# Graph network of four layers: 128-row transfers, single table stores, free last tiles and an unshifted spread of the plain nodes

**Profiler page.** The page is one execution under the profiler, slowest core; times in us unless marked ns, Lnnn a source line. Parts: engine busy times, 40 slices in busy tenths (PEclk is TensorE's granted clock), DMA queues, the critical chain, the costliest instruction groups (busy, mean ns, idle before and its releaser), DMA issues.

```text
span 3987.6 us, 55972 instructions
## 1 busy us (share of the span) xinstructions
PE 2356.6 (59%) x13786; PEld 2022.9 (51%) x13786; DVE 2614.1 (66%) x9665; ACT 1697.7 (43%) x4065; POOL 2624.9 (66%) x2507
## 2 busy tenths in 40 slices
PE   4787318768878727556573747557375655747400
PEld 4566216756856516456463636546364654637400
DVE  5677754544534568869686878848778786967720
ACT  0456765542446545344443435324354524434300
POOL 7877784756743217667667676766767765766767
PEclk9777659578878858677675858668576766857555
DMA  5333233222221122232323232232322323232331
GB/s 111 101 111 76 60 81 91 60 69 73 60 61 45 45 76 69 72 101 77 103 70 107 63 105 76 70 104 74 106 63 83 97 72 99 77 99 66 96 74 28
DMA packets 159137, 316.16 MB, mean 79 GB/s; under 512 B 94496, under 2 KB 99404, under 8 KB 158317
## 3 DMA queue, kind: packets, MB, share of 16 engines
q1 hardware_dynamic: 62897, 161.40, 13.5%
q0 software_dynamic: 89760, 112.73, 12.5%
q10 hardware_dynamic: 6160, 38.40, 3.4%
HBM read 146.40 MB, written 164.81 MB: 78 GB/s over the span
## 4 chain that ended last, share of the span: by engine, by line
POOL 18%; PE 12%; issue 12%; DVE 9%; DMA 7%; ACT 2%; DVEq 2%; ACTq 1%; POOLq 0%; SPq 0%
POOL MG L611 15%; PE PS L954 4%; PE PA L1039 3%; DMA LX<-in_x 3%; PE PB L973 3%; POOL out L632 3%; DMA MG<-tab,sidx 3%; PE PT L964 2%; DVE bst L1281 2%; ACT LH L659 1%; DVE LH L1582 1%; DVE TE L1299 1%; DVEq L1817 1%; DMA tab<-HD 1%; DVE LX L1477 1%
## 5 line engine op out<-in xcount | busy, mean ns | idle before, releaser
L611 POOL DMA_INDIRECT MG<-tab,sidx x2000 | 1987.4, 994 | 1165.6 <-issue 939.9
L954 PE MATMUL PS<-MG,EQ 125*125 125x96 f32 x4200 | 853.2, 339 | 882.7 <-DMA MG<-tab,sidx 762.0
L954 PEld LDWEIGHTS PS<-MG,EQ 125*125 125x125 f32 x4200 | 777.1, 253 | 966.1 <-issue 751.0
L659 ACT ACTIVATE LH<-LX,lnv 125x96 f32<-125x96 f32 x1200 | 447.2, 455 | 685.1 <-DVE lnv L1267 684.8
L973 PE MATMUL PB<-W,UT 97*125 97x96 f32 x3202 | 486.2, 302 | 152.3 <-DVE UT L1302 110.8
L973 PEld LDWEIGHTS PB<-W,UT 97*125 97x125 f32 x3202 | 453.4, 215 | 210.6 <-issue 190.3
L1281 DVE BATCH_NORM_STATS2 bst<-LX 125x6 f32<-125x96 f32 x1620 | 347.0, 250 | 126.7 <-DMA LX<-in_x 115.1
L964 PE MATMUL PT<-ident,LH 125*96 125x125 f32 x1480 | 282.9, 326 | 234.9 <-ACT LH L659 119.1
L1039 PE MATMUL PA<-HT,W 96*96 96x250 f32 x1200 | 372.0, 415 | 0.0
L810 ACT ACTIVATE UT<-PA,W 96x500 f32<-96x500 f32 x352 | 235.9, 670 | 317.3 <-PE PA L1039 211.2
L1826 DVE TENSOR_TENSOR HD<-PS,HD 125x384 f32<-125x384 f32 x400 | 221.1, 553 | 209.5 <-PE PS L954 206.0
(11 more groups left out here) (212 smaller groups left out, 4032.3 us busy)
## 6 DMA issues: line engine op xcount, KB each, us to landing
tab<-HD SPq DMA_DIRECT2D x84, 840.0 KB
MG<-tab,sidx POOLq DMA_INDIRECT x2000, 2.5
LX<-in_x ACTq DMA_DIRECT2D x20, 840.0 KB
out<-LH ACTq DMA_DIRECT2D x20, 840.0 KB
tab<-LX SPq DMA_DIRECT2D x17, 840.0 KB
tab<-HD SPq DMA_DIRECT2D x21, 672.0 KB
tab<-LH SPq DMA_DIRECT2D x14, 840.0 KB
tab<-HD SPq DMA_DIRECT2D x84, 97.5 KB
```

The costliest lines, as they stand in the source:

```text
L611: gp.indirect_dma_start(MG[:, t % SLOTS, 0:F], None, table, bass.IndirectOffsetOnAxis(sidx[:, t:t + 1], 0)).then_inc(done, 16)
L659: last = A.activation(H[:, k, :], X[:, k, :], func, bias=lnv[:, slot, 1, k:k + 1], scale=lnv[:, slot, 0, k:k + 1])
L954: last = PE.matmul(PS[unit(rnd, ch) % 2][0:P, k * F:(k + 1) * F], EQ[:, t, :], M[:, t % SLOTS, 0:F], start=True, stop=True)
```

**Timings so far.**

| | us |
|---|---|
| median of three runs | 4005.32 |
| lowest, highest | 4001.2, 4007.57 |
| profiled execution, its own time | 3989.73 |
| its span | 3987.6 |

**Computes.**

```python
h = relu(layernorm(x)); x = x + gcn(h)      # two convolutions, relu after each
h = relu(layernorm(x)); x = x + sage(h)     # two convolutions, elu between
h = relu(layernorm(x)); x = x + edge_net(h) # messages and gates from x[src] and edge_attr, gelu, learned norm
h = relu(layernorm(x)); x = x + propagate(h)

def propagate(x):                           # K = 16, ALPHA = 0.1
    h = x
    for _ in range(16):
        h_neighbors = segment_sum(norm * h[row], col, num_segments=N)
        h = 0.9 * h_neighbors + 0.1 * x
    return h
```

**Patch.** The tiles HD, XD, mrow and the index tiles get 128 partitions, with the three additional rows filled with index 0 (gathers) or an index out of bounds (scatters), so all indirect transfers move 128 rows. HD is stored to the table by one transfer of 128 rows in place of two of 112 and 13, and the semaphore counts follow. In `tiles_at` the last eight tiles (QUIET) of each step are no longer placed among the pairs' work but all at once at the next step's start; the span of the five pairs grows from 963 to 1000 of 1000 units and starts at 0 instead of 12. The third normalisation of the lanes (step 2), 20 operations a lane, goes from VectorE (`norm3`) to ScalarE. Some memsets of padding are added at the start, and the index load waits for one of them.

```diff
--- before.py
+++ after.py
@@ -23,7 +23,7 @@
 SLOTS = 20
 LO = 112
 T1 = T + 1
-SROW = P * T1
+SROW = PG * T1
 STEPS = 16
 ALPHA = 0.1
 EPS = 1e-5
@@ -54,8 +54,9 @@
         V, A, PE = nc.vector, nc.scalar, nc.tensor
 
         EQ = sb("EQ", [P, T, P])
-        XD = sb("XD", [P, T1, F])
-        HD = sb("HD", [P, T1, F])
+        XDG = sb("XDG", [PG, T1, F])
+        HDG = sb("HDG", [PG, T1, F])
+        XD, HD = XDG[0:P], HDG[0:P]
         MG = sb("MG", [PG, SLOTS, F + FE])
         M = MG[0:P]
         LX = [sb(f"LX{i}", [P, KT, F]) for i in range(2)]
@@ -68,7 +69,8 @@
         W = sb("W", [128, WCOLS])
         LNG = sb("LNG", [P, 2 * F])
         ident = sb("ident", [P, P])
-        ei = sb("ei", [P, 4, T], I32)
+        eig = sb("eig", [PG, 4, T], I32)
+        ei = eig[0:P]
         ef = sb("ef", [P, 4, T1])
         wgt = sb("wgt", [P, T])
         slot1 = sb("slot1", [P, T])
@@ -83,16 +85,17 @@
         alw = sb("alw", [P, T1])
         eqs = sb("eqs", [P, T])
         sqd = sb("sqd", [P, T1])
-        mrow = sb("mrow", [P, T1, 2])
+        mrowg = sb("mrowg", [PG, T1, 2])
+        mrow = mrowg[0:P]
         mg = mrow[:, 0:T, :]
         slotf = sb("slotf", [P, T])
         sidx = sb("sidx", [PG, T], I32)
-        didx = sb("didx", [P, T1], I32)
+        didx = sb("didx", [PG, T1], I32)
         HB = sb("HB", [T, 2, F])
         AB = sb("AB", [T, 2, T])
         LAST = sb("LAST", [P, CH, T])
         pcol = sb("pcol", [P, 1])
-        bidx = sb("bidx", [P, 1], I32)
+        bidx = sb("bidx", [PG, 1], I32)
         has_b = sb("has_b", [P, 1])
         edge = sb("edge", [P, 3, T], I32)
         ecol = sb("ecol", [T, 4], I32)
@@ -105,7 +108,7 @@
 
         def spread(b):
 
-            return XD[:].rearrange("p t f -> p (t f)")[:, b % 3 * SB * P:(b % 3 + 1) * SB * P]
+            return XD.rearrange("p t f -> p (t f)")[:, b % 3 * SB * P:(b % 3 + 1) * SB * P]
 
         PT = [ctx.enter_context(nc.psum_tensor(f"PT{i}", [128, 512], F32)) for i in range(2)]
         PA = [ctx.enter_context(nc.psum_tensor(f"PA{i}", [128, 512], F32)) for i in range(2)]
@@ -131,6 +134,7 @@
         s_bc = [sem(f"s_bc{b}") for b in range(T // SB)]
         s_eq = sem("s_eq")
         s_init = sem("s_init")
+        s_pad = sem("s_pad")
         s_zero = sem("s_zero")
         s_mapz = sem("s_mapz")
         s_deg = sem("s_deg")
@@ -406,14 +410,14 @@
         N_SLOTS = 6 * (NC + 2)
         LEAD, WORK, END, TAIL = 6, 132, 44, 18
         PAIR_V = LEAD + WORK + END + TAIL
-        STEP_V, PAUSE_V = PAIR_V * PAIRS_G // GROUP, 6
-
-        FIRST_V, SPAN_V = STEP_V // 10, STEP_V * GROUP - 3 * STEP_V // 10
+        STEP_V, PAUSE_V, QUIET = PAIR_V * PAIRS_G // GROUP, 6, 2 * CH
+
+        FIRST_V, SPAN_V = 0, STEP_V * GROUP
 
         def tiles_at(pair, v):
 
             k, f = divmod(FIRST_V + (pair * PAIR_V + v) * SPAN_V / (PAIR_V * PAIRS_G), STEP_V)
-            return min(GROUP * TICKS, int(k * TICKS + max(0, f - PAUSE_V) * TICKS // (STEP_V - PAUSE_V)))
+            return min(GROUP * TICKS, int(k * TICKS + max(0, f - PAUSE_V) * (TICKS - QUIET) // (STEP_V - PAUSE_V)))
 
         def tiles_by(pair, k):
 
@@ -424,6 +428,7 @@
             sp.dma_start(W[:], wts).then_inc(s_const, 16)
             sp.dma_start(ident[:], ident_in).then_inc(s_const, 16)
             sp.dma_start(slot1[:], place[:, 1, :]).then_inc(s_const, 16)
+            sp.wait_ge(s_pad, 1)
             sp.dma_start(ei[:], edges.rearrange("j p t -> p j t")).then_inc(s_const, 16)
             sp.dma_start(dg[:, 0:T, :], ew).then_inc(s_const, 16)
             sp.dma_start(LNG[:], lnp.partition_broadcast(P)).then_inc(s_const, 16)
@@ -509,7 +514,7 @@
 
             def table_rows(k, b):
 
-                wide(sp, group(tabD[k], b), group(HD, b), s_tb[b])
+                sp.dma_start(group(tabD[k], b), group(HDG, b)).then_inc(s_tb[b], 16)
 
             for k in range(4):
                 g = STAGES[k]
@@ -565,7 +570,7 @@
                             edge_rows(b, group(HD, b), s_hb[b])
                         table_rows(6 - i % 2, b)
             for b in range(NG):
-                sp.wait_ge(s_tb[b], 32 * (5 + STEPS))
+                sp.wait_ge(s_tb[b], 16 * (5 + STEPS))
             for b in range(NG - 1):
                 sp.wait_ge(s_hb[b], 32 * (5 + STEPS))
             for b in range(NG):
@@ -582,23 +587,23 @@
             gp.wait_ge(s_const, 16 * 15)
 
             for t in range(T):
-                gp.indirect_dma_start(HD[:, t, :], None, x,
-                                      bass.IndirectOffsetOnAxis(ei[:, 0, t:t + 1], 0)).then_inc(s_xs[t // KT], 16)
+                gp.indirect_dma_start(HDG[:, t, :], None, x,
+                                      bass.IndirectOffsetOnAxis(eig[:, 0, t:t + 1], 0)).then_inc(s_xs[t // KT], 16)
             gp.wait_ge(s_eq, T // SB)
             for t in range(T1):
-                rows = ei[:, 1, t:t + 1] if t < T else bidx[:]
-                gp.indirect_dma_start(XD[:, t, :], None, x, bass.IndirectOffsetOnAxis(rows, 0))\
+                rows = eig[:, 1, t:t + 1] if t < T else bidx[:]
+                gp.indirect_dma_start(XDG[:, t, :], None, x, bass.IndirectOffsetOnAxis(rows, 0))\
                     .then_inc(s_xd[group_of(t // CH)], 16)
             gp.wait_ge(s_deg, 1)
             gp.wait_ge(s_mapz, 64)
             for t in range(T1):
                 gp.indirect_dma_start(nmap, bass.IndirectOffsetOnAxis(didx[:, t:t + 1], 0),
-                                      mrow[:, t, :], None, bounds_check=NN - 1, oob_is_err=False)\
+                                      mrowg[:, t, :], None, bounds_check=NN - 1, oob_is_err=False)\
                     .then_inc(s_maps, 16)
             gp.wait_ge(s_maps, 16 * T1)
             for t in range(T):
-                gp.indirect_dma_start(mg[:, t, :], None, nmap,
-                                      bass.IndirectOffsetOnAxis(ei[:, 0, t:t + 1], 0)).then_inc(s_mapg[t // KT], 16)
+                gp.indirect_dma_start(mrowg[:, t, :], None, nmap,
+                                      bass.IndirectOffsetOnAxis(eig[:, 0, t:t + 1], 0)).then_inc(s_mapg[t // KT], 16)
 
             def gather(table, rnd, turn=None):
 
@@ -614,14 +619,14 @@
             gp.wait_ge(s_slot, EB)
             for k in range(1, 5):
                 for b in range(NG):
-                    gp.wait_ge(s_tb[b], 32 * k)
+                    gp.wait_ge(s_tb[b], 16 * k)
                 gather(tab[k], k)
 
             with gp.Fori(0, STEPS // GROUP) as r:
                 turn = Turn(gp, r)
                 for i in range(GROUP):
                     for b in range(NG):
-                        gp.wait_ge(s_tb[b], turn.at(s_tb[0], GROUP * 32, 32 * (5 + i)))
+                        gp.wait_ge(s_tb[b], turn.at(s_tb[0], GROUP * 16, 16 * (5 + i)))
                     gp.sem_inc(s_turn, 1)
                     gather(tab[5 + i % 2], 5 + i, turn)
             for lane in range(2):
@@ -630,7 +635,7 @@
                 gp.wait_ge(s_res, b + 1)
                 for t in range(*GROUPS[b]):
                     gp.indirect_dma_start(out, bass.IndirectOffsetOnAxis(didx[:, t:t + 1], 0),
-                                          HD[:, t, :], None, bounds_check=NN - 1, oob_is_err=False)\
+                                          HDG[:, t, :], None, bounds_check=NN - 1, oob_is_err=False)\
                         .then_inc(s_out, 16)
             gp.wait_ge(s_out, 16 * T1)
 
@@ -763,14 +768,12 @@
                     for lane in range(2):
                         q = step * 2 + lane
                         X, H = LX[lane], LH[lane]
-                        if step < 2:
-                            act.wait_ge(s_ln, r0(s_ln, LN_OPS * 10, LN_OPS * (st0 + q + 1)))
-
-                            if step == 0:
-                                act.wait_ge(s_hl[lane], r0(s_hl[lane], 32, 32 * (p + 1)))
+                        act.wait_ge(s_ln, r0(s_ln, LN_OPS * 10, LN_OPS * (st0 + q + 1)))
+                        if step == 0:
+                            act.wait_ge(s_hl[lane], r0(s_hl[lane], 32, 32 * (p + 1)))
                         for i in range(NC + 2):
-                            if i < NC and step < 2:
-                                norm(X, H, i, ACT.Relu, (st0 + q) % 2)
+                            if i < NC:
+                                norm(X, H, i, ACT.Identity if step == 2 else ACT.Relu, (st0 + q) % 2)
                             if 1 <= i <= NC:
                                 n = t0 + q * NC + i - 1
                                 act.wait_ge(s_tp, r0(s_tp, 6 * NC, n + 1))
@@ -1325,8 +1328,12 @@
             def sized(v, n):
                 return v.unsqueeze(2).broadcast_to([P, n, F])
 
+            V.memset(eig[:], 0).then_inc(s_pad, 1)
             V.memset(HT[F:F + 1, :, :], 1.0)
             V.memset(sidx[:], 0)
+            V.memset(HDG[:, T:T1, :], 0.0)
+            V.memset(mrowg[:], 0.0)
+            V.memset(didx[:], 1 << 20)
             V.memset(R, 0.0).then_inc(s_zero, 1)
```

(23 more changed lines are left out.)

**Predicted.** The prediction took GpSimd's queue of gathers to set the pace in the 16 propagation steps. Savings of 60 + 25 + 10 = 95 us took 4005 to 3910 us, range 3850 to 3980.

**After the run.** New time over old: 0.9744, so faster.

| | before | changed |
|---|---|---|
| median us | 4004.62 | 3903.69 |
| lowest, highest | 4001.2, 4007.57 | 3894.94, 3905.72 |
| span of the profiled execution | 3987.6 | 3903.8 |

The changed kernel is faster by 2.6%: ratio 0.9744, 95% interval 0.9727 to 0.9761.

What follows compares the result with a forecast made beforehand.

Steps and rivals of the forecast that it cites:

- 60 us from the 16 propagation steps: At step ends, moving plain work from between the last eight tiles saves 3 to 4 us a step, about 60 us.
- 25 us from the final scatters: After the steps, the final 101 scatters lose about 25 us if 125 rows are why they took 1188 against 946 ns.
- Gathers set the pace of the steps: In the 16 steps GpSimd's gathers set the pace, 100 needing about 125 us; idle 15 us a step, nearly all at boundaries.
- The single table store is worth about 0: Storing the table once instead of twice was expected to give about 0.
- The norm on ScalarE only keeps things harmless: In the loop, 91.1 us leave VectorE and about 160 us go to ScalarE; this only keeps the compression harmless.
- 10 us from the early rounds: The other 402 scatters, beside the source stage, were counted as a saving of 10 us.
- The other side that was named: Engines idle through the last eight tiles, 10 us a step, plain work cannot catch up: about 4075 us; slower given 0.08.

**Why the prediction was right in its size and wrong in its parts.**

Forecast were 3910 us within 3850 to 3980, faster; measured were 3903.69 us. The two large terms, 60 us from the 16 propagation steps and 25 us from the final scatters, were measured as 66.2 and 16.9 us in the profiled pair. But the 60 us were laid on the wrong part of the change: that part gave 5 to 13 us of the loop, and two parts that had no term or a term of 0 gave most of the rest. That the total came within 7 us is luck.

**The main cause.** Of the 84 us between the two profiled executions, 66.2 us come from the loop of 16 steps (2317.8 to 2251.6 us) and 16.9 us from the final scatters with 128 rows. In each step gathers for the edges' sums set the pace, and the work of the plain nodes, taken in pairs of blocks, is woven between them. In the loop the largest part of the gain is the wider span over which this plain work is spread, with the single table store next. Each part was put back alone in the changed kernel. The last column is worked out from the ratios to the kernel before measured beside each, and is uncertain by about 15 us either way:

| put back alone | loop, us | median of the run, us (changed: 3903.69) | longer through the ratios, us |
|---|---|---|---|
| the old, denser span of the pairs | +33.2 | 3930.12 | 28 |
| two stores instead of one | +22.5 | 3924.21 | 25 |
| the norm on VectorE | +6.7 | 3904.24 | 14 |
| the last eight tiles among plain work | +5.3 | 3915.03 | 26 |
| 125 rows in the final scatters and three early rounds | -1.1 | 3936.27 | 49 |

The first four loops add up to 67.7 us, near the 66.2 us. Each single loop is one execution, so this shows the order of the parts and not that they are independent. The whole-run times agree that the span and the single store are worth 20 to 28 us each. They do not rank the span, the store and the tiles among each other, and they give the rows more than the 20.9 us of their traces.

**Gathers set the pace of the steps: right.** They take 944 to 946 ns with 0.30 us of issue, before and after, and their mean was 999 and 1001 ns. Nearly the whole gain in the loop is idle time of GpSimd: 204.1 to 154.5 us between the steps and 37.0 to 21.4 us within them. The prediction laid its 15 us of idle time a step nearly all on the boundary; it was 13.6 us there and 2.3 us within the step, and the second is where the wider span acted.

**The freed last tiles give 3 to 4 us a step, 60 us in all: wrong, this is the step that failed.** With the last eight tiles alone freed in the kernel before, the loop gained 12.8 us and the run 0.25% (ratio 0.9975, interval 0.9954 to 0.9997), about 10 us; with them alone put back among the plain work in the changed kernel the loop lost 5.3 us and the median rose from 3903.69 to 3915.03 us, or by 26 us through the ratios. About 15 us did go from between the steps in both comparisons, 1 us a step. The argument read one boundary whose chain ran through plain work, and took that work for the cause of more than half of the mean excess over the shortest boundaries. Much of the excess was elsewhere: boundaries of 16 and 18 us stayed in the changed kernel, at the longest of which a 6.0 KB copy took 7.69 us instead of 2.32 us beside a large load. And in the changed kernel the freed tiles lengthened the waits of gathers for a free slot of their ring of buffers, 32.4 us in place of 15.5 us.

**The spread of the pairs got no term of its own: a missing term of 25 to 35 us.** Stretching five pairs from 963 to 1000 units takes 3.7% of the plain work from beside each gather. Alone in the kernel before it cut the loop by 24.7 us, 22.1 of them within the steps, and the waits of gathers for a free ring slot from 47.5 to 21.4 us. Packing the pairs again but keeping their start at 0 gave 2287.3 us of loop, the same as putting back both start and width (2284.8 us), so it is the width. In the changed kernel the denser span also made the gathers themselves longer, 1616.2 us in all in place of 1600.5.

**The single table store is worth about 0: wrong, about 20 us.** Two stores in place of one took 22.5 us more in the loop and 3924.21 us in the run (ratio to the kernel before 0.9806, interval 0.9774 to 0.9838, against 0.9744, interval 0.9727 to 0.9761, for the whole change). Some two fifths of it are on the last path of each step: the second store is issued 0.30 us later by the same queue, and from VectorE's last addition to the next step's first gather it took 3.49 us instead of 3.04 us at the median, 8.9 us over 15 boundaries. The other 12 us lie inside the steps, and their cause was not found. The single store also shortens the rounds ahead of the loop: from the first gather out of a table to the start of the loop it took 788 to 792 us in the four traces of kernels with two stores, and 777 to 787 us in the six with one.

**The norm on ScalarE only keeps things harmless: right.** With the norm back on VectorE the run took 3904.24 us. VectorE was then 79% busy (76% in the kernel before, where the prediction read 80%) and yet not the limit: the loop waits for transfers and for the order in which TensorE comes to the sums.

**128 rows shorten the final scatters by 25 us: right in the mechanism, somewhat over in size.** With 125 rows put back a scatter took 1187 ns instead of 971, and the last gather's end to the last scatter's end 195.2 instead of 167.3 us. But the span ended 10.8 us after the last scatter in place of 3.8, so 20.9 us net, and 16.9 us between the kernels before and after. The Trainium skill, page "DMA: Bandwidth & Descriptors", section "Why a DMA increments its semaphore by 16 and not by 1", says that a transfer runs on the largest number of DMA engines, 16 at most, that divides its slowest dimension; by that 125 rows use 5 and 128 rows 16. The trace agrees. A scatter of 128 rows left 32 packets: 16 of eight rows each (at most 3072 B) and 16 of 4 B. A scatter of 125 rows left 64: ten of 11 rows and five of three, which is five shares of 25 rows, then 33 of 12 or 44 B that carry no row, and 16 of 4 B. (A row whose index is out of bounds counts 4 B in its packet.) They landed after 2.2 and 2.9 us at the median. That the additional packets are what makes the instruction longer on GpSimd is likely but was not tested apart.

**10 us from the early rounds: not seen in the profiled pair, and not settled.** The last of GpSimd's transfers of the source stage ended at 531 us instead of 640, and yet the first gather from a table began at 687.0 instead of 686.5 us. GpSimd only waited longer for the first table's store, as its waits in the changed kernel show (us in total, times, longest us):

```profile
POOL MG L616 <- DMA tab<-HDG: 155.7, 1, 155.7
```

So at most a small part of 108 us saved on GpSimd reaches the first table. How much is less certain than one pair suggests: that gather began at 675 to 691 us, 684 in the mean, in the six traces of kernels with 128 rows in these early rounds, and at 686 to 701 us, 693 in the mean, in the four with 125 rows in all or three of the four rounds. A gain near the forecast 10 us would fit these as well.

**The other side that was named,** engines idle through the last eight tiles and plain work that cannot catch up, 4075 us, exists at most in small: with the tiles freed the waits for a ring slot were 17 us longer in the changed kernel, and no longer in the kernel before.

**What to carry to other kernels.**

Where two streams of work are woven into one program order, the density of the second beside the first is a term of its own: look at what the pacing queue waits for within a step, not only at the step's end. One boundary whose chain runs through foreign work does not show that this work causes the mean excess; list all boundaries first and see which kinds they are. A second transfer on the last path costs its issue at every step, even if the shortest step does not show it. And before a shortened queue is counted, look for what else its successor waits for: 108 us saved on GpSimd moved the next stage by nothing in the profiled pair, and by some 9 us between the means of ten traces.

**What the runs showed of the hardware that was not expected.**

A gather is slower while VectorE works on two wide tensors that both lie in SBUF. This comes from laying the trace's instructions over each other in the loop of the changed kernel. For 172 gathers no VectorE instruction of more than 100 ns ran beside them: their mean was 944 ns, and none took more than 961 ns. For 614 gathers a TENSOR_TENSOR instruction with both inputs in SBUF ran beside them for over 250 ns: their mean was 1086 ns, and 49% took over 1050 ns. For 357 gathers it was an instruction of similar length that takes one input from PSUM, where TensorE leaves its sums: their mean was 948 ns, and 2% took over 1050 ns. Of the 312 gathers above 1050 ns, 306 had such a pair of SBUF tensors beside them. The Trainium skill, page "SBUF — State Buffer", section "SBUF: two separate sides", says that VectorE with two SBUF inputs and a GpSimd instruction that reads SBUF take a shared pair of ports exclusively, one at a time; these figures agree in direction.

The first of the final scatters took 18.5 us in both kernels (18587 ns before, 18494 ns after), and its cause is not shown by the profile. After the last scatter 10.8 us follow with 128 rows and 3.8 us with 125, when nothing but the row counts differs; why is not shown either.
